# The last pair's warp: the sums of products move from VectorE to TensorE

**Profiler page.** How to read it: one execution, slowest core, us unless ns; L and a number is a source line. 1 busy time by engine, 2 the same in 40 slices (tenths; PEclk the granted TensorE clock), 3 DMA queues, 4 the chain that set the end, 5 groups by cost and what they waited for, 6 DMA issues and landing times.

```text
span 4191.5 us, 97819 instructions
## 1 busy us (share of the span) xinstructions
PE 3220.0 (77%) x41448; PEld 2068.8 (49%) x41448; DVE 3108.6 (74%) x5290; ACT 1539.5 (37%) x2289; POOL 109.4 (3%) x285
## 2 busy tenths in 40 slices
PE   3699579977896779977797779967798779975107
PEld 1366236644464536644464545644465545653106
DVE  6600869968797769958797778958798687955992
ACT  1032146423552236413452236413453235514321
POOL 0000000000000000000000000000000000000000
PEclk9899689978898889978898789978899689987555
DMA  1000000110001000010001000010001000010000
GB/s 42 16 2 19 19 1 3 33 35 16 2 18 52 1 16 3 18 51 16 2 18 35 18 17 2 18 51 16 1 14 39 18 16 2 3 51 16 0 16 16
DMA packets 27071, 76.93 MB, mean 18 GB/s; under 512 B 5600, under 2 KB 23392, under 8 KB 23392
## 3 DMA queue, kind: packets, MB, share of 16 engines
q1 hardware_dynamic: 26592, 70.26, 5.3%
HBM read 41.34 MB, written 16.06 MB: 14 GB/s over the span
## 4 chain that ended last, share of the span: by engine, by line
DVE 45%; PE 30%; issue 16%; ACT 4%; DVEq 2%; DMA 2%; SPq 1%; POOL 0%; ACTq 0%; POOLq 0%
DVE arena_v L1636 13%; DVE xP L1442 10%; DVE arena_v L1628 8%; PE bank L545 7%; PE bank L726 3%; PE bank L809 3%; PE bank L667 2%; PE bank L835 2%; PE bank L819 2%; PE bank L637 2%; PE bank L766 2%; PE bank L906 2%; PE bank L684 1%; DVE h L1442 1%; DVE gmax L1596 1%
## 5 line engine op out<-in xcount | busy, mean ns | idle before, releaser
L1628 DVE TENSOR_TENSOR arena_v<-arena_v,hr_f 128x392 f32<-128x392 f32 x1600 | 863.1, 559 | 70.7 <-ACT arena_v L1185 43.6
L667 PE MATMUL bank<-S,w_qk 64*128 64x448 f16 x8400 | 816.1, 351 | 0.4 <-ACT qa L1130 0.4
L1636 DVE TENSOR_TENSOR arena_v<-arena_v 128x392 f32<-128x392 f32 x1280 | 714.6, 558 | 3.9
L667 PEld LDWEIGHTS bank<-S,w_qk 64*128 64x128 f16 x8400 | 402.3, 93 | 399.5 <-issue 5.7
L1442 DVE SCALAR_TENSOR_TENSOR xP<-S,w_w_l,xP 128x3136 f32<-128x3136 f32 x128 | 445.8, 3483 | 8.3 <-DVE arena_v L1847 0.9
L766 PE MATMUL bank<-h,w_off 64*128 64x385 f16 (+3 forms) x3456 | 315.9, 340 | 144.9 <-ACT off L1169 126.6
L684 PE MATMUL bank<-S,w_v 64*64 64x224 f16 x16800 | 420.9, 257 | 0.9 <-issue 0.9
L684 PEld LDWEIGHTS bank<-S,w_v 64*64 64x64 f16 x16800 | 406.4, 106 | 22.1 <-issue 21.5
L1181 ACT ACTIVATE arena_v<-off,hatk 128x392 f32<-128x392 f32 x640 | 335.0, 610 | 96.5 <-DVEq L1711 94.6
L766 PEld LDWEIGHTS bank<-h,w_off 64*128 64x128 f16 x3456 | 177.5, 98 | 277.5 <-issue 151.3
L1169 ACT ACTIVATE off<-bank,w_div 64x392 f32<-64x392 f32 x256 | 149.0, 582 | 347.1 <-PE bank L766 343.6
(11 more groups left out here) (209 smaller groups left out, 4181.8 us busy)
## 6 DMA issues: line engine op xcount, KB each, us to landing
arena_v<-heads SPq DMA_DIRECT2D x112, 224.0 KB, 4.0
h<-in_x SPq DMA_DIRECT2D x8, 1568.0 KB, 6.6
off<-xV SPq DMA_DIRECT2D x8, 1568.0 KB, 7.2
out<-off SPq DMA_DIRECT2D x8, 1568.0 KB, 5.2
heads<-qa SPq DMA_DIRECT2D x16, 196.0 KB, 2.2
hr_f<-in_off_l SPq DMA_DIRECT2D x1, 1152.0 KB, 5.5
p<-in_p_l SPq DMA_DIRECT2D x2, 112.0 KB, 2.8
w_w_l<-in_w_l SPq DMA_DIRECT2D x1, 192.0 KB, 2.4
```

The lines of the kernel that those rows point to most:

```text
L667: last = mm(two[im], w_qk[ps, wl, t, :], st[ps, hl, RC * c + dy:RC * c + dy + RC, dx:dx + W], start=(t == 0 and n == 0), stop=(t == K5 * K ...
L1628: op((ky, kx, "m"), V.tensor_tensor(rc(out, W), rc(wx[:, kx, :], W), hr[:, r0 + ky:r0 + ky + SUBR, kx:kx + W], ALU.mult))
L1636: op((ky, kx), V.tensor_tensor(row, row, wtmps[:, kx % 2], ALU.add))
```

**Old kernel.**

| what | value |
|---|---|
| time, median of 3 runs | 4197.12 us (4186.31 to 4202.34) |
| the profiled execution | 4193.39 us, its span 4191.5 us |
| last warp, first product of VectorE starts | 3845.58 us |
| last warp, last addition onto x starts | 4078.8 us |
| VectorE busy, 3850 to 4050 us | 47.1 to 48.8 us of each 50 us |
| TensorE busy, 3850 to 4050 us | 11.31, 12.21, 6.90, 0.00 us of each 50 us |
| granted TensorE clock in the same four stretches | 0.64, 0.64, 0.57, 0.50 |
| TensorE, the 54 matmuls of one offset part | 4.45 us (starts at 3820.68) to 7.09 us (starts at 3847.88) |

**Reference program.**

```python
x = x + _L0_conv_ref(_gn(x), ...)
x = x + _L1_conv_ref(_gn(x), ...)      # linear attention
x = x + _L2_conv_ref(_gn(x), W_off)    # the warp
x = x + _L3_conv_ref(_gn(x), ...)      # clustering

def _L2_conv_ref(x, W_off):
    offsets = conv3x3(x, W_off)                  # two per pixel and channel
    cy = clip(offsets[..., 0] + gy, 0, H - 1)
    cx = clip(offsets[..., 1] + gx, 0, W - 1)
    ...                                          # four corners by floor and ceil of cy, cx
    v_t = v_lt + fy * (v_rt - v_lt)
    v_b = v_lb + fy * (v_rb - v_lb)
    out = v_t + fx * (v_b - v_t)
```

**Modification.** In the last warp alone, VectorE makes the 25 products of a band and the 5 products with the hat of y, in a ring of four buffers. TensorE adds them up in PSUM: each is a matmul with the identity as weights, float32, 128 x 392. The five products of one row of taps go to one bank, the five weighed rows to another. VectorE reads a row sum straight from PSUM for its product with the hat of y, and adds the band's sum onto x once. A fifth buffer's product waits until the first has been summed. The fallback for large offsets (`general`) is moved out to a function of its own, unchanged. The other seven warps stay as they were.

```diff
+SUM_ITEMS = []
+for _ky in range(TAPS):
+    for _kx in range(TAPS):
+        SUM_ITEMS.append((_ky, _kx))
+        if _ky and _kx == 1:
+            SUM_ITEMS.append((_ky - 1, "y"))
+SUM_ITEMS.append((TAPS - 1, "y"))
 ...
+            def l2_sum(s):                                   # TensorE
+                for n, (ky, k) in enumerate(SUM_ITEMS):
+                    g = s * len(SUM_ITEMS) + n
+                    if g == 0:
+                        pe.wait_ge(pa.free.sem, pa.free.at(PAIRS - 1, PA_USES))
+                    pe.wait_ge(item_made.sem, item_made.at(0, g + 1))
+                    b = pa.banks[2 + s % 2] if k == "y" else pa.banks[ky % 2]
+                    first, end = (ky == 0, ky == TAPS - 1) if k == "y" else (k == 0, k == TAPS - 1)
+                    mm(b[:, 0:SUB], wt["ident"][:, :], wring[:, g % 4, :], start=first, stop=end)\
+                        .then_inc(item_summed.sem, 1)
 ...
                 if v is not None:
                     l2_off(v, 1, 1)
+                if v is not None and p is None:
+                    l2_sum(0)
+                    l2_sum(1)
 ...
                     if v is not None and c in OFF_AT:
                         l2_off(v, OFF_AT[c], 1)
+                    if v is not None and p is None and c < NSUB - 1:
+                        l2_sum(c + 1) if c else None
 ...
+            def l2_step_summed(v, s):                        # VectorE
 ...
+                    for n, (ky, k) in enumerate(SUM_ITEMS):
+                        g = base + n
+                        if g >= 4:
+                            dve.wait_ge(item_summed.sem, item_summed.at(0, g - 3))
+                        if k == "y":
+                            dve.wait_ge(item_summed.sem, item_summed.at(0, base + SUM_ITEMS.index((ky, TAPS - 1)) + 1))
+                            V.tensor_tensor(wring[:, g % 4, :], pa.banks[ky % 2][:, 0:SUB], wy[:, ky, :], ALU.mult)\
+                                .then_inc(item_made.sem, 1)
+                        else:
+                            V.tensor_tensor(rc(wring[:, g % 4, :], W), rc(wx[:, k, :], W),
+                                            hr[:, r0 + ky:r0 + ky + SUBR, k:k + W], ALU.mult).then_inc(item_made.sem, 1)
+                        if n == 20 and s + 1 < NSUB:
+                            peak(v, s + 1)
+                    dve.wait_ge(item_summed.sem, item_summed.at(0, base + len(SUM_ITEMS)))
+                    V.tensor_tensor(xs, pa.banks[2 + s % 2][:, 0:SUB], xs, ALU.add).then_inc(dve_v.sem, 1)
 ...
-                    l2_step(v, 0)
+                    (l2_step if p is not None else l2_step_summed)(v, 0)
```

More of the change, by code:

```diff
@@ L101 @@
 KZ = DROWS - HEADS2
+SUM_ITEMS = []
[5 more added lines that the diff above has]
+SUM_ITEMS.append((TAPS - 1, "y"))
+WARP_LINKS = 2 * TAPS * TAPS + TAPS
 class Signal:
@@ L206, in build @@
         wrows = av[:, 4 * TAPS * SUB:(4 * TAPS + 2) * SUB].rearrange("p (b f) -> p b f", b=2)
+        wring = av[:, 4 * TAPS * SUB:(4 * TAPS + 4) * SUB].rearrange("p (b f) -> p b f", b=4)
         wtmps = av[:, (4 * TAPS + 2) * SUB:(4 * TAPS + 4) * SUB].rearrange("p (b f) -> p b f", b=2)
@@ L308, in build @@
         warped = sig("warped", NSUB)
+        item_made = sig("item_made")
+        item_summed = sig("item_summed")
         pooled = sig("pooled")
@@ L1597, in peak, with general @@
                                 ALU.max, apply_absolute_value=True).then_inc(off_max.sem, 1)
+            def general(v, s, r0, xs, wx):
+                cx, cy, hx, hy = (wx[:, k, :] for k in range(4))
+                wrow, wtmp = wrows[:, 0], wtmps[:, 0]
+                for t, cc in ((1, cx), (0, cy)):
+                    g = wt["grid"][:, None, :].to_broadcast([P, SUBR, W]) if t else \
+                        wt["grid"][:, r0:r0 + SUBR].unsqueeze(2).to_broadcast([P, SUBR, W])
+                    V.tensor_tensor(rc(cc, W), rc(off[:, s % 4, t, :], W), g, ALU.add)
+                    dve.drain()
+                    V.tensor_scalar(cc, cc, 0.0, float(H - 1), ALU.max, ALU.min)
+                V.memset(yv[:, 0:1], 0.0)
+                dve.drain()
+                with dve.Fori(0, H) as yy:
+                    V.tensor_scalar(hy, cy, yv[:, 0:1], None, ALU.subtract)
+                    V.memset(wrow, 0.0)
+                    V.memset(yv[:, 1:2], 0.0)
+                    dve.drain()
+                    V.scalar_tensor_tensor(hy, hy, -1.0, hy, ALU.mult, ALU.min)
+                    V.tensor_scalar(yv[:, 0:1], yv[:, 0:1], 1.0, None, ALU.add)
+                    dve.drain()
+                    V.tensor_scalar(hy, hy, 1.0, 0.0, ALU.add, ALU.max)
+                    with dve.Fori(0, W) as xx:
+                        V.tensor_scalar(hx, cx, yv[:, 1:2], None, ALU.subtract)
+                        dve.drain()
+                        V.scalar_tensor_tensor(hx, hx, -1.0, hx, ALU.mult, ALU.min)
+                        V.tensor_scalar(yv[:, 1:2], yv[:, 1:2], 1.0, None, ALU.add)
+                        dve.drain()
+                        V.tensor_scalar(hx, hx, 1.0, 0.0, ALU.add, ALU.max)
+                        dve.drain()
+                        V.scalar_tensor_tensor(wrow, hx, hr_f[:, bass.ds(yy * EW + xx + (R * EW + R), 1)], wrow,
+                                               ALU.mult, ALU.add)
+                        dve.drain()
+                    V.tensor_tensor(wtmp, hy, wrow, ALU.mult)
+                    dve.drain()
+                    V.tensor_tensor(xs, xs, wtmp, ALU.add)
+                    dve.drain()
@@ new lines, in l2_step_summed @@
+            def l2_step_summed(v, s):
+                r0 = ORDER[s] * SUBR
+                xs = xV[:, ORDER[s] * SUB:(ORDER[s] + 1) * SUB]
+                wy, wx = hat[:, s % 2, 0], hat[:, s % 2, 1]
+                dve.wait_ge(near_known.sem, near_known.at(v, s + 1))
+                settle(dve)
+                near = dve.value_load(gflag[0:1, s % 2:s % 2 + 1], min_val=0, max_val=1)
+                dve.wait_ge(hats.sem, hats.at(v, 2 * s + 2))
+                if s == 0:
+                    dve.wait_ge(edges.sem, edges.at(v, 3))
+                settle(dve)
+                base = s * len(SUM_ITEMS)
+                with dve.If(near):
+                    for n, (ky, k) in enumerate(SUM_ITEMS):
[13 more added lines that the diff above has]
+                    V.tensor_tensor(xs, pa.banks[2 + s % 2][:, 0:SUB], xs, ALU.add).then_inc(dve_v.sem, 1)
+                    tick(dve_v)
+                    dve.wait_ge(dve_v.sem, dve_v.at(v, links[dve_v]))
+                    settle(dve)
+                with dve.Else():
+                    if s + 1 < NSUB:
+                        peak(v, s + 1)
+                    dve.sem_inc(item_made.sem, len(SUM_ITEMS))
+                    dve.wait_ge(item_summed.sem, item_summed.at(0, base + len(SUM_ITEMS)))
+                    general(v, s, r0, xs, wx)
+                    dve.sem_inc(dve_v.sem, 1)
+                dve.sem_inc(dve_v.sem, WARP_LINKS - 1)
+                links[dve_v] += WARP_LINKS - 1
+                dve.sem_inc(warped.sem, 1)
+                last = stats_of(xV, 3, ORDER[s], SUB)
+                if s == NSUB - 1:
+                    last.then_inc(dve_v.sem, 1)
@@ L1967, in body @@
                 if v is not None:
-                    l2_step(v, 1)
+                    step_ = l2_step if p is not None else l2_step_summed
+                    step_(v, 1)
                 if p is not None:
@@ L1972, in body @@
                     for s in range(2, NSUB - 1):
-                        l2_step(v, s)
+                        step_(v, s)
                 if p is not None and more:
@@ L1976, in body @@
                 if v is not None:
-                    l2_step(v, NSUB - 1)
+                    step_(v, NSUB - 1)
             def step(p, v, u, more=True):
```

**Outcome.** Run time stayed within half a per cent, up by 0.24%.

| what | before | after |
|---|---|---|
| time, median of 14 runs each | 4195.17 us | 4202.16 us (4198.89 to 4215.24) |
| ratio after to before, 95% interval | | 1.0024 (1.0013 to 1.0035) |
| span of the profiled execution | 4191.5 us | 4197.7 us |
| last warp: first product to start of the last addition onto x | 3845.58 to 4078.8: 233.2 us | 3842.39 to 4085.08: 242.7 us |

The change makes the kernel 0.24% slower by the ratio, which goes by the means: they lie 10 us apart, the medians 7.0 us. The warp itself became 9.5 us longer, so the two agree. Ahead of the warp nothing changed beyond the 3 us by which it starts earlier, and from the start of the last addition onto x to the end it is 112.7 us before and 112.6 after. The warp's own length is the better measure in what follows, because its start moved by up to 19 us between profiled executions whose work up to there is the same.

What follows compares the result with a forecast made beforehand. TensorE was to bound the last warp with 30 float32 matmuls a band: 3855.0 + 8 x 24 - 2.3 + 34 (stalls) + 12 (clock) = 4090.7 us against 4079.4, 11 us longer. Forecast 4207 us, range 4188 to 4232.

Steps and rivals of the forecast that it cites:

- TensorE becomes the limit at 0.66 us a matmul, a band is 24 us: Last warp: TensorE replaces VectorE as limit; 29 x 0.66 = 19.1 us plus a tail make 24 us a band.
- The tail behind them: End of each band, engines taking turns: product 0.7, its matmul 1.1, addition to next first product 2.3, that product 0.6 us.
- two terms (0.7 and 1.1): In a band's tail: the last product with y 0.7 us, its matmul with load 1.1 us.
- The first sum stands behind an offset part that ends 9.4 us after the first product: Start of the last warp: the first sum waits for offset part (1, 1), which ended at 3855.0 before.
- Bands 2 and 4 start 19 us after the band before has ended, 17 us late each: Last warp: these sums wait behind an offset part, starting 19 us after the band before instead of 2.3.
- The chain named: Ahead of the sums of bands 2 and 4: hats 0.8 + 8.8 us, emptying banks 2.4, offset part's matmuls 7.1.
- The clock drops at about five of eight bands, 2.4 us each, 12 us in all: Last warp: TensorE idles some 3 us between bands, so its clock drops at five, costing 12 us.
- The clock will not be held at half: Last warp: a clock held at half was the bad case, 14 us a band more, over 4300 us.
- What follows the warp is unchanged: Behind the last warp: the rest of the kernel was expected to stay as it was.
- The sum, 11 us longer: End of the last warp: the terms sum to 4090.7 us against 4079.4 before, 11 us longer.
- At best 6 us earlier: Last warp: clock full between bands, offset parts 4.5 us instead of 7.1; warp ends 6 us earlier, at 4191 us.

**Why the prediction was right.**

The prediction was 4207 us with a range of 4188 to 4232; 4202.16 was measured, 0.24% more than before. The main cause of the outcome, shown by runs: taking 24 of 55 operations a band off VectorE made the bands shorter by 43 us in all, and 52 us were lost again, 41 of them in three stalls by the order in which TensorE and ScalarE have their work in their programs, 11 to TensorE's clock. With the stalls and the falls of the clock taken away together, 42 of the 52 us came back.

How the two sums come about, from the changed kernel's trace. Undisturbed, the warp would take 190.7 us: 0.7 from the first product to the first sum, seven bands of 24.0 to 24.3, and 21.3 to the last addition. Before it took 233.2, so the bands gave 42.5. To the 190.7 come 8.0 us because the first sums stood behind an offset part, 17.2 and 15.5 us because the sums of bands 2 and 4 did, and 11.3 us by which five streams (a stream is the first 29 of a band's 30 matmuls) were longer than 19.55: 242.7, as measured. The 190.7 is a sum and no run; the shortest float32 warp measured is 200.6 us, since the offset parts take time on TensorE in any order.

Point by point:

- *TensorE becomes the limit at 0.66 us a matmul, a band is 24 us.* Held: 29 matmuls took 19.55 us at the full clock (0.67 each) and bands followed each other by 24.0 us. The tail behind them, put at 4.7 us with two terms (0.7 and 1.1) that no row gave, took 4.4. With the products in float16, one record a matmul, the warp fell by 56.7 us and VectorE set the band again at 18.7 us; so it is what TensorE does for a float32 sum, not the four buffers, that makes 24.
- *The first sum stands behind an offset part that ends 9.4 us after the first product.* 8.7 were measured, because the part ran in 6.49 us and not in 7.09.
- *Bands 2 and 4 start 19 us after the band before has ended, 17 us late each.* 19.4 and 17.7 us were measured. The chain named (hats 8.8, emptying 2.4, matmuls 7.1) stood in the trace as 8.8, 2.4 and 7.5 us the first time; the second time the matmuls took 5.85. (The kernel before already had a part of 7.55 us, at 3915.22, above the 4.45 to 7.09 that the forecast went by.) Two runs moved only the order. With the banks emptied ahead of the hats the warp was 12.7 us shorter; with the sums ahead of the offset part 29.5 us shorter, some 4 of them by the clock, and the kernel took 4171.4 us, ratio to before 0.9931 (0.9908 to 0.9954).
- *The clock drops at about five of eight bands, 2.4 us each, 12 us in all.* Five bands, 1.7 to 2.6 us each, 11.3 us. With four matmuls run in each of these gaps, whose result nothing reads, the streams took 19.4 to 19.9 us and the warp was 10.3 us shorter. That the 12 us came out was partly luck: the forecast had no row that says which gap drops the clock, and none for the 2.4 us.
- *The clock will not be held at half.* Held, with 0.90 granted over the warp.
- *What follows the warp is unchanged.* Held: 112.7 us before, 112.6 after, from the start of the last addition onto x to the end.
- *The sum, 11 us longer.* It was 11.3, and the warp grew by 9.5 us. The 1.8 us between them lie in the small misses above. On the 4197.12 us before, 11.3 us make 4208.4 and not 4207; beside the 1.8 us, the way from there to 4202.16 is the median before, which is 4195.17 us with 14 runs, and the medians' distance, 7.0 us where the two profiled warps differ by 9.5.
- *At best 6 us earlier.* This counts the faster matmuls in two of the three parts that hold up sums; with the third it would be 8.5 us. Neither came: one such part ran in 5.85 us, the others in 6.49 and 7.53.

With all three corrections together (the sums of band 0 and of bands 2 and 4 ahead of their offset parts, and the held clock behind two bands) the warp took 200.6 us and the kernel 4157.6, ratio 0.9920 (0.9890 to 0.9950). In its profiled execution, as in that of the kernel with only the gaps filled, another 18 us went behind the warp, where the clock rose for a reason that no run shows; so the 42.1 us of the warp are what the corrections are shown to give. So the idea of the change was sound, and its place in the engines' programs undid it.

**What to carry to other kernels.**

When an engine that had slack takes over work from the one that bounds the kernel, every wait already in its program becomes a wait of the critical path. Before the move, list what stands ahead of the new work in program order on that engine and on those it waits for, and price each wait; a reordering that changes no instruction made the warp 29.5 us shorter here, three times the loss. Before a saving elsewhere is read from a kernel's time, look whether the clock was the same in the stretches that were not touched. And price a float32 matmul by its records: for sums with the identity it was 0.67 us against VectorE's 0.48 us between operations, so one engine's saving of 24 operations became another's limit.

**What the runs showed of the hardware.**

- TensorE's granted clock fell from 2.4 to 1.2 GHz although the engine worked far longer than it idled. Gaps of 2.7 to 3.1 us, each behind 0.9 us of work and another gap of 0.7, were followed by 1.7 to 2.6 us of loss in all five cases in the changed kernel (granted clock 0.87 to 0.92 over these streams, 1.00 over band 0's); behind the two bands whose gap an offset part filled at once, the part took 4.66 us both times. Filling the gaps with unread matmuls paid back 10.3 us. The Trainium skill, "TensorE: Matmul & The Clock Gate", section "What's actually happening", puts it thus: "the default state is throttled, and activity releases the throttle". The trace agrees in these gaps.
- Activity did not always release it. Behind the warp of the changed kernel TensorE was busy 46.0 of the 50 us from 4100 to 4150 and the granted clock stayed at 0.50. In two of the seven profiled executions it rose in that stretch, with the same instructions, and 112.6 us became 94.6 and 95.1. The cause stays open.
- The clock mattered little to float16 sums. Their warp ran at a granted clock of 0.60 and was still the shortest: in band 1 (3881.2 to 3898.2) the granted clock was 0.50, and VectorE still made its products 0.48 us apart and waited for TensorE only at the band's last two operations, 0.67 and 0.60 us.
- VectorE pays almost nothing for reading PSUM: the product with the hat of y took 567 ns from PSUM, against 559 ns for the same product from SBUF before (medians). The Trainium skill, "VectorE: DVE Perf Modes", section "The TRN2 errata — SBUF-src ops pay a fixed extra latency per instruction", has fixed terms of 58 cycles from SBUF and 120 from PSUM. At that page's 0.96 GHz that would be, as an estimate, 65 ns between the two; 8 ns were measured here, and the measurement decides. The same section's formula for a float32 addition, (N + 151) / 0.96, makes, as an estimate, 566 ns at N = 392, close to both.
